# Second-layer messages as one f32 product per unit, and a batch loop written out

### Which function is being tuned?

```python
s = x @ w_se.T + b_se
sq = jnp.sum(s * s, axis=-1)
dist = sq[:, :, None] + sq[:, None, :] - 2.0 * jnp.einsum('bnd,bmd->bnm', s, s)
A = jnp.exp(-dist) * mask                    # mask is the adjacency, 1024 x 1024 per graph
msg = jax.nn.relu(x @ w_msg.T + b_msg)
x_nmp = jnp.einsum('bnm,bmd->bnd', A, msg)   # the sum of the messages
```

### Which lines change?

The messages `msg` stay f32 in one tile, `gw` (the masked exponentials) stays f32, and one f32 matmul per unit takes both; the steps that made f16 halves of the unit (`unit_halves`, on ScalarE and VectorE) and of the messages (the low half) are gone. VectorE's product of unit u now waits until `message(u-2)` has read the buffer that it writes over; before, it waited for the low half of unit u-2. The loop over batches is a Python loop, so all nine cycles are written out.

```diff
-        g_hl = side[:, 2, :].bitcast(f16).rearrange("p (k h n) -> p k h n", k=2, h=2)
+        msg = by_tile(side[:, 2, :])
...
-            with eng.Fori(0, B // 2 - 1) as i:
+            for i in range(B // 2 - 1):
                 cycle(i * 2 + 1, i * 2, 1)
                 cycle(i * 2 + 2, i * 2 + 1, 0)
...
             def load_adj(a, pa, t):
-                if t == 0:
-                    made(sp, "g_lo_made", a, 0)
+                if t == 0 and not (isinstance(a, int) and a == 0):
+                    made(sp, "xn_made", a, 0)
...
             def message(a, pa, u):
                 i, t = u // T, u % T
                 if u == 0:
-                    both(a, "m_hi_made", "m_lo_made")
+                    both(a, "msg_made")
                 if t == 0:
                     may_fill(pe, a, f"nmp{i}")
-                made(pe, "g_hi_made", a, u + 1)
-                made(pe, "g_lo_made", a, u + 1)
-                last = three(slot["QA0"], m_hi[:, t, :], m_lo[:, t, :],
-                             g_hl[:, u % 2, 0, :], g_hl[:, u % 2, 1, :],
-                             start=t == 0, stop=t == T - 1)
+                made(pe, "g_made", a, u + 1)
+                last = mm(slot["QA0"], msg[:, t, :], gw[:, u % 2, :], t == 0, t == T - 1)
...
             def message_in_b(a, pa):
                 made(act, "msg_pre", a, 1)
-                act.activation(m_hi, by_tile(fa[:, :]), ACT.Relu).then_inc(S["m_hi_made"], 1)
+                act.activation(msg, msg, ACT.Relu).then_inc(S["msg_made"], 1)
...
-            def unit_halves(a, pa, u):
-                made(act, "g_made", a, u + 1)
-                if u - 2 == T - 1:
-                    wait_full(act, a, "nmp0")
-                elif u >= 2:
-                    made(act, "g_used", a, u - 1 - (u - 2 >= T))
-                copy(g_hl[:, u % 2, 0, :], gw[:, u % 2, :], "g_hi_made")
...
             def message_in(a, pa):
                 q = wait_full(dve, a, "msg")
-                made(dve, "xc_lo_made", a, 1)
-                dve.scalar_tensor_tensor(by_tile(fa[:, :]), by_tile(q[:, :]), 1 / WS,
+                made(dve, "d_made", a, 2)
+                dve.scalar_tensor_tensor(msg, by_tile(q[:, :]), 1 / WS,
                                          bias_row(R_BM), mul, add).then_inc(S["msg_pre"], 1)
-
-            def message_in_b(a, pa):
-                made(dve, "m_hi_made", a, 1)
-                dve.scalar_tensor_tensor(m_lo[:, :, :], by_tile(fa[:, :]), 0.0, m_hi, mx, sub)\
-                    .then_inc(S["m_lo_made"], 1)
...
             def unit(a, pa, u):
                 q = wait_full(dve, a, f"mask{u}")
                 made(dve, "exp_made", a, u + 1)
-                if u >= 2:
-                    made(dve, "g_lo_made", a, u - 1)
+                if u - 2 == T - 1:
+                    wait_full(dve, a, "nmp0")
+                elif u >= 2:
+                    made(dve, "g_used", a, u - 1 - (u - 2 >= T))
                 dve.tensor_tensor(gw[:, u % 2, :], expd[:, u % 2, :], q, mul)\
                     .then_inc(S["g_made"], 1)
-
-            def unit_halves(a, pa, u):
-                made(dve, "g_hi_made", a, u + 1)
-                minus(g_hl[:, u % 2, 1, :], gw[:, u % 2, :], g_hl[:, u % 2, 0, :], "g_lo_made")
```

More of the change, by code:

```diff
@@ L138, in gnn_stack_kernel @@
         y_lo = sb("y_lo", [P, T, D], f16)
-        m_hi, m_lo = y_hi[:, :, 0:D], y_lo
         rinv2 = sb("rinv", [P, 2, T])
@@ L197, in gnn_stack_kernel @@
             "conv1_made c_hi_made c_lo_made c2_made xc_made xc_hi_made xc_lo_made msg_pre "
-            "m_hi_made m_lo_made s_made sq_made sv_made sp1_made sv1_made sp2_made "
-            "sv2_made d_first d_second d_made exp_made g_made g_used g_hi_made g_lo_made "
+            "msg_made s_made sq_made sv_made sp1_made sv1_made sp2_made "
+            "sv2_made d_first d_second d_made exp_made g_made g_used "
             "xn_made xn_hi_made xn_lo_made tanh_r tanh_z hid_made u_made v_made cand_made "
@@ L213, in gnn_stack_kernel @@
                "d_first": 2, "d_second": 2, "d_made": 2,
-               "exp_made": UNITS, "g_made": UNITS, "g_used": UNITS - 2, "g_hi_made": UNITS,
-               "g_lo_made": UNITS, "xn_made": 2, "xn_hi_made": 2, "xn_lo_made": 2,
+               "exp_made": UNITS, "g_made": UNITS, "g_used": UNITS - 2, "xn_made": 2, "xn_hi_made": 2, "xn_lo_made": 2,
                "sr_made": H, "pad_made": T, "e_made": T, "z_made": T * H, "relu_made": T * H,
@@ L253, in gnn_stack_kernel @@
         ACT_START = ("t_hi_made", "h3_made", "pT_made", "sr_made", "x1T_hi")
-        DVE_START = ("z_made", "zr_made", "hop_read", "g_lo_made", "r3_made")
+        DVE_START = ("z_made", "zr_made", "hop_read", "r3_made")
         PE_START = ()
@@ L1040, in _ @@
             run(act, norm0_b=norm0_b, late=lambda name: int(name in SLOW), x0T=x0T, adjacency=adjacency, aggregate_in=aggregate_in, x1T=x1T, conv1=conv1,
-                conv2_b=conv2_b, message_in_b=message_in_b, s_rows=s_rows, unit=unit,
-                unit_halves=unit_halves, received=received, gates=gates, candidate=candidate, norm1=norm1, x2T=x2T, project=project,
+                conv2_b=conv2_b, message_in_b=message_in_b, s_rows=s_rows, unit=unit, received=received, gates=gates, candidate=candidate, norm1=norm1, x2T=x2T, project=project,
                 s_right=s_right, scores=scores, probs=probs, to_sbuf=to_sbuf, to_turn=to_turn, x3T=x3T, h3=h3_, hop=hop)
@@ L1428, in _ @@
                 norm0=norm0, x1T=x1T, conv1=conv1, conv2=conv2, conv2_b=conv2_b,
-                message_in=message_in, message_in_b=message_in_b, s_rows=s_rows,
-                s_sum=s_sum, s_parts=s_parts, s_sides=s_sides, unit=unit, unit_halves=unit_halves,
+                message_in=message_in, s_rows=s_rows,
+                s_sum=s_sum, s_parts=s_parts, s_sides=s_sides, unit=unit,
                 received=received, norm1_b=scaled(1), norm2_b=scaled(2), gates=gates, gates_b=gates_b, candidate=candidate, norm1=norm1,
```

### What did one profiled run look like?

One profiled execution on the slowest core, in us unless ns is written; L12 is line 12 of the kernel. 1 busy time (PEld: TensorE's weight loads), 2 busy tenths in 40 slices (PEclk: granted clock), 3 DMA queues, 4 the chain that ended last, 5 costly groups with the idle time before them and its releaser, 6 DMA issues. The chain is left out here.

```text
span 2266.9 us, 43053 instructions
## 1 busy us (share of the span) xinstructions
PE 1739.3 (77%) x16627; PEld 1281.9 (57%) x16627; DVE 1639.1 (72%) x3279; ACT 1287.8 (57%) x1817; POOL 151.9 (7%) x168
## 2 busy tenths in 40 slices
PE   3585678887887778786888877877788867888755
PEld 2432565476555665466654765556654666547645
DVE  2254679777896678768797778967787687967962
ACT  2122667636683476726676366834767366744960
POOL 0000000001000100001000010001000010001201
PEclk8687799998899889998899989999899989999778
DMA  3100200102000110002001030002101020000100
GB/s 103 38 0 19 84 20 20 38 3 102 19 29 20 66 49 20 34 6 94 20 20 38 3 103 20 29 20 73 41 20 38 1 94 29 10 20 11 56 2 11
DMA packets 32441, 80.48 MB, mean 36 GB/s; under 512 B 4938, under 2 KB 14696, under 8 KB 32104
## 3 DMA queue, kind: packets, MB, share of 16 engines
q1 hardware_dynamic: 31080, 73.45, 9.7%
q0 software_dynamic: 1152, 4.19, 0.5%
HBM read 73.44 MB, written 4.19 MB: 34 GB/s over the span
## 5 line engine op out<-in xcount | busy, mean ns | idle before, releaser
L1011 ACT ACTIVATE work<-work,ebias 128x1024 f32<-128x1024 f32 x256 | 293.8, 1148 | 186.4 <-DVE work L1344 185.6
L796 PE MATMUL QB<-ident,work 128*128 128x128 f32 x2048 | 297.1, 298 | 30.1 <-ACT work L1011 25.2
L1344 DVE TENSOR_TENSOR work<-work 128x1024 f32<-128x1024 f32 x256 | 304.9, 1219 | 13.7 <-ACT work L1004 13.7
L1314 DVE CUSTOM_DVE_ANT_0 work<-escore,sr 128x1024 f32<-128x1024 f32 x256 | 306.4, 1221 | 7.6 <-ACT sr L873 4.0
L1004 ACT ACTIVATE work<-work,sl 128x1024 f32<-128x1024 f32 x256 | 286.8, 1145 | 39.9 <-DVE zmax L1314 39.9
L796 PEld LDWEIGHTS QB<-ident,work 128*128 128x128 f32 x2048 | 261.9, 155 | 65.5 <-issue 24.5
L579 PE MATMUL R<-work,h 128*32 128x128 f32 x4096 | 269.8, 289 | 31.1 <-DVE attn L1357 31.1
L579 PEld LDWEIGHTS R<-work,h 128*32 128x32 f32 x4096 | 231.0, 116 | 75.5 <-issue 66.7
L873 ACT ACTIVATE work<-QB 128x1024 f32<-128x1024 f32 x256 | 259.3, 1013 | 11.6 <-PE QB L796 9.3
L579 PE MATMUL R<-work,t_hi 128*128 128x128 f16 x2048 | 176.3, 221 | 5.1 <-DVE work L1100 5.1
L579 PE MATMUL R<-work,t_lo 128*128 128x128 f16 x1024 | 174.8, 221 | 0.0
(11 more groups left out here) (209 smaller groups left out, 3732.7 us busy)
## 6 DMA issues: line engine op xcount, KB each, us to landing
side<-in_adj SPq DMA_DIRECT2D x64, 512.0 KB, 3.6
escore<-in_adj SPq DMA_DIRECT2D x64, 512.0 KB, 3.3
x<-in_x SPq DMA_DIRECT2D x8, 512.0 KB, 5.2
out<-x POOLq DMA_DIRECT2D x8, 512.0 KB, 5.2
work<-in_L_gnn_conv_w SPq DMA_DIRECT2D x1, 1088.0 KB
work<-in_L_gnn_w_ih SPq DMA_DIRECT2D x1, 384.0 KB
work<-in_L_gnn_w_hh SPq DMA_DIRECT2D x1, 192.0 KB
escore<-in_L_gnn_w_se SPq DMA_DIRECT2D x9, 1.5 KB
```

The costliest lines, as they stand in the source:

```text
L796: last = pe.transpose(q[:, col(j)], zbuf[:, h, col(j)], ident[:, :])
L1011: act.activation(zbuf[:, h, :], zbuf[:, h, :], ACT.Exp, bias=ebias[:, t, h:h + 1], scale=SLOPE2, accum_out=rsum[:, t, h:h + 1])\
L1314: dve.tensor_tensor_reduce(out=zbuf[:, h, :], in0=e, in1=sr[:, h, :], scale=1.0, scalar=-3e38, op0=add, op1=mx, accum_out=zmax[:, t, h:h + ...
L1344: dve.tensor_tensor(zbuf[:, h, :], zbuf[:, h, :], relu[:, h % 2, :], add)\
```

### What were the times without the change?

| | |
|---|---|
| time, median of 3 runs | 2257.39 us (2256.33 to 2259.81) |
| span of the profiled execution | 2266.9 us |
| TensorE matmul busy | 1739.3 us (77%), 16627 instructions |
| TensorE weight load busy | 1281.9 us (57%) |
| VectorE busy | 1639.1 us (72%), 3279 instructions |
| ScalarE busy | 1287.8 us (57%), 1817 instructions |
| GpSimd busy | 151.9 us (7%) |
| HBM read, written | 73.44 MB, 4.19 MB (34 GB/s) |

### Did it help?

Slower: a run takes 1.8% more time than it did.

| | before | after |
|---|---|---|
| time, median of 4 runs | 2258.60 us (2256.33 to 2261.77) | 2297.37 us (2295.29 to 2298.17) |
| ratio | | 1.0179, 95% interval 1.0162 to 1.0196 |
| span of the profiled execution | 2266.9 us | 2293.5 us |
| TensorE matmul busy | 1739.3 us | 1771.9 us |
| VectorE busy | 1639.1 us | 1554.8 us |

The kernel became 1.8% slower, 38.8 us by the medians, although VectorE works 84 us less and ScalarE 59 us less.

The account below looks back on a forecast made before the run. The prediction took a new loop of waits between TensorE and VectorE to bound the units' slots: +35 us in seven batches, some 4 in batch 0, less 16 and about 8 saved, sum +15: 2272 us, range 2238 to 2300.

Parts of the forecast that it names:

- The ring and its length: In the units' slots, VectorE's product waits for message(u-2) and mask(u+1) for that product: at least 3.24 us a slot.
- the 3.0 us a slot of the kernel before: From first to last exponential, 15 slots take 45.0 us before the change; against 3.24 this gives 3.6 us a batch.
- slots in which VectorE comes late: Some slots of the units' stage raise its loss from 3.6 to about 5 us a batch, +35 us in seven batches.
- Batch 0: The batch with no attention beside its units was to lose some 4 us.
- The price of an f32 message: On TensorE, a message as four f32 instructions costs 0.87 us, against 0.65 us for three f16 instructions.
- The credit for the low half of the messages and the rounding behind the last unit: A VectorE pass and two rounding steps leave the path: together about 2 us a batch, 16 us saved.
- The credit for the loop: TensorE's 2.78 us stall at each loop jump goes, at the entry and both jumps back: about 8 us saved.
- the 24 us of credits: Savings set against the slower slots: 16 us from the removed low-half and rounding steps, about 8 us from loop stalls.
- The rival that was named: Relieved VectorE and ScalarE let attention run ahead, slots stay at 3.0 us, time about 2235 us; chance of faster 0.27.

### Why the prediction held in direction and missed in size

**Outright: the main cause.** The change makes VectorE's product of a unit wait for the message two units back, while TensorE's next mask, directly behind that message, waits for this product. This ring paces the second layer's stage. Opened with a third buffer, and nothing else changed, the kernel took 0.9819 of before in place of 1.0179 (2225.74 us against 2297.37, in separate sets of runs). Closed in the old kernel, by adding the one wait to f16 halves, it cost 1.17%, 27 us. The forecast was 2272 us; 2297.37 was measured, inside the range of 2238 to 2300 but a loss of 39 us where 15 were forecast.

**The ring and its length: right; what it was compared with: not.** The forecast summed the mask, attention matmuls, the message, VectorE's product and a hand-over to 3.24 us a slot. The profile shows 3.22 us in slots with one group of transposes, and 48.86 us for 15 slots (3.26 each) in batches 2 and 4. But the 3.0 us a slot of the kernel before, from which the forecast counted 3.6 us a batch, was read in batch 6, and that batch holds a slow patch. TensorE's granted clock is 0.50 of full speed there, its 1.2 GHz level, at 1706 to 1709 us. In four of the seven batches before (2, 3, 4 and 6) the first group of 32 attention matmuls takes 2.89 to 3.27 us and the stage 45.0 to 45.3; in the other three, where the clock has risen again before that group, it takes 1.94 us and the stage 43.5 to 43.7, which is 2.91 us a slot. The changed kernel has both kinds too: 48.86 us in batches 2 and 4, near 51 in the other five. Of these, batch 1 was read closest: clock 0.50 at 387 to 390 us, after idle gaps of 1.58, 2.13 and 0.41 us, and the same group, which takes 1.94 us in batch 2, takes this long:

```profile
389.22 3.44 PE L577 MATMUL R<-work,h 128*32 128x128 f32 x32
```

Like with like, the ring cost 5.2 us a batch where the clock was back in time and 5.7 where it was not. The forecast of 5 a batch, 35 in all, came near the 40 and 38 us of the two profiles partly by luck: it had 3.6 from the ring and added the rest for slots in which VectorE comes late, while in fact VectorE stood waiting for the message (179.6 us in all). Batch 0 lost 3.5 us, forecast 4.

**The price of an f32 message: right, and not the cause by itself.** It was forecast at 0.87 us against 0.65. TensorE's busy time grew by 32.6 us in all. The Trainium skill, "FP8 and Floating Point Precision", section "TensorE Precision Notes", says that true FP32 takes four passes through the array; the trace agrees, two instructions at a pace of 0.44 us against one f16 instruction at 0.22. With the ring open this price is more than paid by what VectorE and ScalarE save: f32 messages with a third buffer took 0.9819 of before, the written-out loop alone 0.9933, so the f32 form with its buffer is worth about 25 us. Inside the closed ring the longer message does lengthen the slot; how much of the loss that makes was not separated.

**The credit for the low half of the messages and the rounding behind the last unit, "together about 2 us a batch, 16 us": wrong.** This is the first failed term. From the first norm's application to the first exponential a batch takes 69.6 us where it took 69.8; the removed pass of VectorE was worth 0.2 us. From the last exponential to the gate's tanh it takes 10.76 us against 10.60, because the ring still holds back the messages that are left. With the third buffer the same stretch takes 9.84 us. The timeline of TensorE at the end of batch 3's units after:

```profile
966.95 0.39 PE L577 MATMUL QA<-t_hi,ident 128*128 128x512 f16 x1 [0.56 <-DVE side L1219]
...
967.18 0.38 PE L577 MATMUL QA<-t_lo,ident 128*128 128x512 f16 x1
...
967.39 3.03 PE L577 MATMUL QA<-side 128*128 128x512 f32 x6
```

The last exponential starts at 966.43. The three remaining messages start only 0.96 us later and take 3.03 us in a row. Before, these rows read:

```profile
956.98 0.58 ACT L937 ACTIVATE side<-R 128x512 f32<-128x512 f32 x1
957.10 0.60 PE L579 MATMUL QA<-side,y_hi 128*128 128x512 f16 x2
...
960.01 0.59 PE L579 MATMUL QA<-side,y_hi 128*128 128x512 f16 x2 [1.25 <-DVE side L1100]
```

The old wait of 1.25 us for the rounding is gone, but the later start and the longer products have eaten it. The credit is about nothing, not 16 us; and even with the ring open it is about 1 us a batch, half of what was forecast.

**The credit for the loop, "about 8 us": wrong inside this change.** This is the second failed term; it counted the stall of 2.78 us that the profile before shows at each jump of the loop. Alone, the written-out loop gave 15 us (0.9933 of before). Beside the f32 messages it gave nothing: the changed kernel, run once more, took 2300.23 us, and with its loop put back 2293.50. In the written-out kernel the step from message to product is 0.10 us longer (1.16 against 1.06 us), and the ring is made of such steps: over 15 slots in seven batches that could be up to 10 us, and the profiles show the stage of the units 7 and 9 us longer.

So the loss was 39 us where 15 were forecast because the 24 us of credits all but failed to arrive. The stages of the units grew by 44 and 42 us in the two profiles of the changed kernel, batch 0 included, and the timed runs by 39 and 37, so about 5 us came off elsewhere. This remainder is rough: one execution differs from another by several us, and by the span of the first profile alone it would be 17.

The rival that was named, attention matmuls that fill faster and hold a slot at 3.0 us, did not happen: slots took 3.26 us or more. A relief of VectorE and ScalarE moves nothing that stands behind a waiting mask in TensorE's own order. The Trainium skill, "TensorE: Matmul & The Clock Gate", section "Step-by-step: what each phase is for", says that matmuls stay in program order and only weight loads are pulled ahead; the trace agrees, with 0.56 us of idle TensorE ahead of the mask in slot after slot while the attention matmuls stood behind it. That the order matters was shown: with the message moved directly behind the mask of the slot before, so that attention matmuls stand between message and next mask, the kernel took 0.9906 of before.

### What carries over to other kernels?

When a step that copies data between two engines is removed, look at what its output buffer was for: the copy also let the producer write on while the consumer still read. Draw the new wait into the in-order programs of both engines and add up the ring; if it is longer than a slot, give the buffer a third copy, or put independent work between the consumer and the next instruction that waits. Read the length of a slot before the change in several batches, since a slow stretch of the clock in one of them hides part of the cost. Count a removed step as a gain at the end of a stage only if nothing in the new ring delays the same point, and do not add the gain of a separate edit that was never measured beside it.

### What did the runs show of the hardware that was not expected?

Writing the batch loop out saved 0.67% (15 us) in the old kernel, twice the jump stalls that the profile showed. In the changed kernel it lengthened the time from the start of a message to VectorE's product that waits for it from 1.06 to 1.16 us. Within one run of the kernel with the loop, the batches in the loop mostly show 1.06 and the two written-out ones 1.16. Why the same wait is answered 0.10 us later in written-out code is open.
